# Product-key layers: eight picks from triangular candidate ranges, sum maxima ahead of the first join, gelu's table loaded behind the exponential

## The chip, the cores and the metric

One NeuronCore of one Trainium2 chip runs the whole program in one launch. The metric is device time in microseconds (us) for one execution; lower is better. The engines go by the profile's names: PE is the matrix engine (PEld its weight loads), DVE the vector engine, ACT the scalar engine, POOL the GpSimd engine, SP the queue that issues transfers. Each engine runs its own list of instructions in order and waits on semaphores for the others.

## What is computed

The program is a chain of eight residual layers over 2048 tokens of width 128. Seven stages follow the first one in the kernel: `[mixture, head_attention, mixture, time_mix_attention, product_keys, state_space, product_keys]`. The change touches only `product_keys`, which runs twice, as the fifth and as the last layer. Its part of the reference (8 heads, 32 keys in each of two tables, 8 places kept, 1024 experts):

```python
q = (xn @ w_q.T).reshape(b, n, 2, h, kd).transpose(2, 0, 1, 3, 4)
sim = jnp.einsum('pbnhd,hkpd->pbnhk', q, keys)
s, i = jax.lax.top_k(sim, k)
sx, sy = (s[0], s[1])
ix, iy = (i[0], i[1])
all_scores = (sx[..., :, None] + sy[..., None, :]).reshape(b, n, h, k * k)
all_idx = (ix[..., :, None] * nk + iy[..., None, :]).reshape(b, n, h, k * k)
scores, pk = jax.lax.top_k(all_scores, k)
idx = jnp.take_along_axis(all_idx, pk, axis=-1)
...
o = jnp.einsum('bnd,bnhkd->bnhk', inputs, w_down)
o = jax.nn.gelu(o, approximate=False) * jax.nn.softmax(scores, axis=-1)
return jnp.einsum('bnhk,bnhkd->bnd', o, w_up)
```

`xn` is a normalised copy of the layer's input. The best 8 sums of a head come from two sorted lists of 8, so only sums whose ranks x and y satisfy (x+1)(y+1) <= 8 can be among them; the kernel keeps 20 candidates that cover these.

## The kernel before, in words

`product_keys` (L1632) handles the tokens as 8 pairs of 128-token tiles, `p` = 0 to 7. Every engine's list is written out by hand, one block for each engine, and works on pair p and pair p+1 at the same time.

For pair p+1 the choice of experts goes through these steps (DVE unless said): `sim` on PE (L1703) and `sims_out` on ACT (L1801) give the 2 x 256 similarities of each token tile; `top_keys` takes 32 top-8 maxima (L1959); `top_numbers` finds their indices in two halves of 16 (L1971); POOL's `sums` adds the 20 candidate sums (L1894, written `cand`); `top_sums` takes 16 maxima of them (L1980), then 16 index searches (L1986) and `shifted` for the softmax (L1989). ACT copies the positions to 16-bit numbers (`positions`, L1819) and takes the exponential (`exponentials`, L1824). POOL's `keys` adds the candidates' expert numbers (L1894, written `cand_key`). `pick` turns positions into expert numbers: a comparison of the candidate's number with the position over 20 candidates x 8 places x 16 heads (L1996, into `hit`), a product with the expert numbers (L1999), and a sum over the candidates by four folds (L2005) and a last addition in `experts` (L2013), which also splits the expert number (L2017, L2018) and makes the shares (L2020 to L2025).

`turn` on PE (L1725) transposes the split numbers and shares, ACT's `turned_parts_out` (L1835 to L1837) brings them back as `shareT`, `highT`, `lowT`, and DVE's `low_part` (L2031), `share_rows` (L2036, L2040) and two `one_hot` instructions (L2045) build the operands of `outer`.

For pair p the weighting goes on: `outer` on PE (L1739) is 256 small matmuls in four quarters; ACT copies one part of each quarter (`high_out_of`, L1844), DVE joins it with the other (`join`, L2057, four for each pair, named by half and quarter: join 00, 01, 10, 11), POOL multiplies with the gelu values (`weigh`, L1920, one for each half), and PE's `out` (L1754) multiplies with the expert table. The gelu values come from PE's `activations` (L1712, four groups) and ACT's `gelus` (L1807).

The order on DVE between the two pairs is what the change touches:

```python
one_hot(p, 0)
one_hot(p, 1)
if not last(p):
    top_numbers(p + 1, 0)
join(p, 0, 0)
...
join(p, 0, 1)
if not last(p):
    top_sums(p + 1)
join(p, 1, 0)
if not last(p):
    pick(p + 1)
    experts(p + 1)
join(p, 1, 1)
```

After join 11 come `top_keys(p + 2)` and `low_part(p + 1)`, and then the next pair's `share_rows`. On POOL the order is `sums(p + 1)`, `weigh(p, 0)`, `keys(p + 1)`, `weigh(p, 1)`; on PE `outer`, `sim(p + 2)`, two groups of `activations(p + 1)`, `turn(p + 1)`, the other two groups, `out(p)`.

Of the kernel before, what the change touches and what calls it, by code (L numbers as in the profile page):

```python
# [24 lines left out]
PH, NK = 8, 32  # L25
# [1593 lines left out]
FOLDS = 4  # L1619
# [12 lines left out]
def product_keys(nc, k):  # L1632
# [5 lines left out]
    with ctx:  # L1638
# [53 lines left out]
        with nc.Block() as block:  # L1692
# [82 lines left out]
            def _(e):  # L1775
# [40 lines left out]
                def positions(p):  # L1816
                    wait(e, pos_ready, p + 1)
                    wait(e, hit_ready, p)
# [30 lines left out]
                normalise(0)  # L1849
                normalise(1)  # L1850
                sims_out(0)
# [31 lines left out]
            def _(e):  # L1883
# [50 lines left out]
            def _(e):  # L1934
# [15 lines left out]
                def top_keys(p):  # L1950

                    wait(e, a_used, sim_use(p) + 2)
                    wait(e, cand_ready, p)
                    e.sem_inc(settled, 1)
                    for t in range(2):
                        for w in range(2):
                            for h in range(PH):
                                g = (w * PH + h) * NK
                                i = e.max(tops[:, w, t * PH + h, :], sims[:, t, g:g + NK])  # L1959
                    i.then_inc(tops_ready, 1)  # L1960
# [14 lines left out]
                def top_sums(p):  # L1975
# [5 lines left out]
                    i.then_inc(best_ready, 1)  # L1981
                    wait(e, best_ready, p + 1)
# [9 lines left out]
                def pick(p):  # L1992
# [3 lines left out]
                    e.tensor_tensor(hit[:, :, :, :].rearrange("p c k h -> p c (k h)"), number[:, :, :],  # L1996
                                    across(posf[:, :, :].rearrange("p k h -> p (k h)"), CAND), ALU.is_equal).then_inc(hit_ready, 1)
                    wait(e, hit_ready, p + 1)
                    e.tensor_tensor(hit[:, :, :, :], hit[:, :, :, :],  # L1999
                                    cand_key[:, :, :].unsqueeze(2).broadcast_to([128, CAND, TOPK, 2 * PH]), ALU.mult).then_inc(picked, 1)  # L2000
                    wait(e, picked, p + 1)
                    n, left = 0, CAND
                    while left > 2:
                        half = left // 2
                        e.tensor_tensor(hit[:, 0:half, :, :], hit[:, 0:half, :, :], hit[:, left - half:left, :, :], ALU.add).then_inc(folded, 1)  # L2005
# [159 lines left out]
```

## Time and profile before

| what | value |
|---|---|
| median of 3 runs | 1373.81 us (1367.88 to 1375.77) |
| the profiled execution's own time | 1373.56 us |
| its span, first to last instruction | 1371.8 us |
| mean granted TensorE clock | 0.805 of full speed |
| busy over the span | PE 1088.8 us (79%), DVE 1072.5 us (78%), ACT 631.6 us (46%), POOL 524.5 us (38%) |
| the two product-key stages in the span | about 601 to 890 us and 1072 to 1363 us (its normalisation in front included) |

A row of a timeline gives the start in us from the span's first instruction, the busy time in us, the engine, the line of the kernel, the operation, the tiles it writes and reads, and how many instructions were merged; in brackets stands the idle time of the engine before it and who ended it. The trace calls an index search FIND_INDEX8 with a MATCH_VALUE_LOAD ahead of it, and a top-8 maximum MAX8. Engines overlap, so no engine's busy time is time of the whole. The last chain of waits that the page shows covers only the final store and says nothing about these stages; they are read pair by pair.

### The profile page before, as it was taken

What the parts mean: (1) busy time and instruction counts of PE and PEld (TensorE: products, weight loads), DVE (VectorE), ACT (ScalarE), POOL (GpSimd) and SP (SyncE); (2) the same over time, 40 slices, a digit from 0 to 9 for tenths busy, and PEclk for the clock granted to TensorE, in tenths of its full rate; (3) what the DMA queues carried; (4) which work ended last, traced back from release to release, by engine and by line L of the source; (5) the groups of instructions that cost most, each with busy time, mean ns of one, the idle gap of its engine ahead of it and who ended that gap; (6) DMA issues with size and microseconds to landing.
All of it is one profiled execution on the core that took longest, in us unless ns stands there. A gap on an engine that the chain in (4) does not pass through costs nothing. (4 is left out here: it accounts for less than half of the span.)

```text
span 1371.8 us, 25973 instructions
## 1 busy us (share of the span) xinstructions
PE 1088.8 (79%) x8921; PEld 730.9 (53%) x8921; DVE 1072.5 (78%) x3603; ACT 631.6 (46%) x1048; POOL 524.5 (38%) x459
## 2 busy tenths in 40 slices
PE   6579995788887998543999998866666549999987
PEld 2246762233334774212888878812222148887887
DVE  4649986766617996858999998369999599999981
ACT  4356765144455776433333433165555423444330
POOL 1238994000013995210223222119999113222221
PEclk9789996599998999766666677688999866677775
DMA  7000004213100000000000000000000000000001
GB/s 195 1 0 1 0 1 120 66 31 43 25 1 1 1 1 0 0 0 1 3 2 3 2 2 2 1 0 1 0 0 0 0 1 2 2 2 2 2 2 32
DMA packets 29363, 18.90 MB, mean 14 GB/s; under 512 B 2859, under 2 KB 28220, under 8 KB 29244
## 3 DMA queue, kind: packets, MB, share of 16 engines
q1 hardware_dynamic: 26072, 14.74, 5.1%
q10 hardware_dynamic: 3172, 2.62, 0.6%
q8 instruction: 68, 1.11, 0.3%
q14 instruction: 51, 0.42, 0.1%
HBM read 12.96 MB, written 4.19 MB: 13 GB/s over the span
## 5 line engine op out<-in xcount | busy, mean ns | idle before, releaser
L1739 PE MATMUL psum<-rows,onehot 64*64 64x32 f16 x4096 | 261.5, 296 | 29.6 <-DVE onehot L2045 29.6
L1739 PEld LDWEIGHTS psum<-rows,onehot 64*64 64x64 f16 x4096 | 259.6, 219 | 32.8 <-DVE onehot L2045 32.5
L600 POOL TENSOR_TENSOR hl<-h,hcut 128x512 fp32r<-128x512 f32 x128 | 183.3, 1465 | 47.2 <-DVE hcut L130 47.2
L1920 POOL TENSOR_TENSOR WG<-WG,G 128x1024 f32<-128x1024 f32 x32 | 75.6, 2364 | 246.0 <-DVE WG L2057 246.0
L1433 POOL TENSOR_TENSOR Bu<-Bs,dtu 128x512 f32<-128x512 f32 x64 | 133.9, 2119 | 6.1 <-ACT Bs L1542 5.0
L1844 ACT ACTIVATE high_part_of<-psum 128x512 f32<-128x512 f32 x64 | 38.3, 598 | 206.2 <-PE psum L1739 206.2
L992 ACT ACTIVATE P<-psum 128x1024 f32<-128x1024 f32 x64 | 65.5, 1024 | 100.7 <-PE psum L1039 100.7
L130 DVE TENSOR_SCALAR hcut<-h 128x512 uint32<-128x512 uint32 x128 | 110.1, 901 | 0.0
L680 ACT ACTIVATE h<-psum,smallT 128x512 f32<-128x512 f32 x128 | 85.1, 687 | 38.7 <-PE psum L138 38.6
L1144 DVE TENSOR_REDUCE m<-psum 128x2 f32<-128x512 f32 x128 | 81.2, 684 | 24.1 <-PE psum L1018 21.8
L1598 DVE TENSOR_TENSOR_SCAN h<-Ab,Bu 128x512 f32<-128x512 f32 x64 | 94.9, 1482 | 2.8 <-POOL Bu L1433 2.2
L1712 PE MATMUL psum<-zT,key_inT 128*64 128x128 f32 x1024 | 73.5, 305 | 29.0 <-ACT G L1807 16.4
L1712 PEld LDWEIGHTS psum<-zT,key_inT 128*64 128x64 f32 x1024 | 65.1, 155 | 50.3 <-ACT sims L1801 29.7
L1894 POOL TENSOR_TENSOR cand<-tops 128x128 f32<-128x128 f32 (+1 forms) x64 | 20.3, 348 | 186.0 <-DVE onehot L2045 144.3
L1971 DVE FIND_INDEX8 topi<-tops,sims 128x8 uint32<-128x32 f32 x512 | 83.1, 187 | 0.0
L778 DVE TENSOR_TENSOR h<-psum,h 128x512 f32<-128x512 f32 x128 | 81.9, 680 | 1.4 <-PE psum L628 1.4
L688 ACT ACTIVATE hh<-hcut 128x512 fp32r<-128x512 f32 x128 | 73.7, 623 | 15.1 <-DVE hcut L130 15.1
L2057 DVE TENSOR_TENSOR WG<-psum,high_part_of 128x512 f32<-128x512 f32 x64 | 44.1, 688 | 40.1 <-ACT high_part_of L1844 40.1
L1018 PE MATMUL psum<-slots 48*128 48x256 bf16 x256 | 53.4, 323 | 27.5 <-DVE m L1144 19.0
L1054 PE MATMUL psum<-P,Vh 128*32 128x256 f32 x512 | 71.6, 403 | 3.9 <-ACT P L992 2.9
L2045 DVE TENSOR_TENSOR onehot<-low_no,lowT 128x4096 f16<-128x4096 f16 x32 | 71.8, 2284 | 0.0
L1754 PE MATMUL psum<-WG,key_out 64*128 64x128 f32 x1024 | 65.8, 287 | 5.4 <-POOL WG L1920 5.4
(295 smaller groups left out, 2311.5 us busy)
## 6 DMA issues: line engine op xcount, KB each, us to landing
slots<-attention_parts SPq DMA_DIRECT2D x32, 96.0 KB
attention_parts<-parts ACTq DMA_DIRECT2D x18, 128.0 KB, 3.7
slots<-attention_parts SPq DMA_DIRECT2D x32, 64.0 KB
xin<-in_L_attn_a_x_dram SPq DMA_DIRECT2D x4, 256.0 KB, 4.3
w<-in_L_ffn_w_dram SPq DMA_DIRECT2D x1, 1024.0 KB, 5.4
key_out<-in_L_ffn_key_out_dram SPq DMA_DIRECT2D x2, 512.0 KB
slots<-attention_parts SPq DMA_DIRECT2D x32, 32.0 KB
out_dram<-xout SPq DMA_DIRECT2D x4, 256.0 KB, 2.7
```

Of the source, the lines that this page charges most:

```text
L130: return e.tensor_scalar(dst.bitcast(U32), src.bitcast(U32), CUT, CUT, ALU.logical_shift_right, ALU.logical_shift_left)
L600: e.tensor_tensor(hl[:, x % 4, s, :], h[:, x % 4, s, :], hcut[:, x % 4, s, :], ALU.subtract).then_inc(low_ready, 1)
L680: e.activation(h[:, x % 4, s, :], k.bank[j % 4][:, :], ACT.Relu, bias=k.b1[:, j:j + 1]).then_inc(h_ready, 1)
L688: e.activation(hh[:, x % 4, s, :], hcut[:, x % 4, s, :], ACT.Copy).then_inc(hh_ready, 1)
L778: e.tensor_tensor(h[:, x % 4, s, :], k.bank[W0 + x % 2][:, :], h[:, x % 4, s, :], ALU.mult).then_inc(hw_ready, 1)
L1144: e.tensor_reduce(m[:, g // 8, h:h + 2], k.bank[g % 2].rearrange("p (a t) -> p a t", a=2), AX.X, ALU.max)\
L1433: e.tensor_tensor(Bu[:, c, :], Bs[:, c, :], dtu[:, chunk(c)], ALU.mult).then_inc(bu_ready, 1)
L1598: e.tensor_tensor_scan(h[:, c, :], Ab[:, c, :], Bu[:, c, :], 0.0, ALU.mult, ALU.add).then_inc(h_ready, 1)
L1712: mm = e.matmul(k.bank[A0 + t % 2][r * LOW:(r + 1) * LOW, j * 128:(j + 1) * 128], k.key_inT[:, (4 * t + j) * LOW:(4 * t + j + 1) * LOW], k ...
L1739: mm = e.matmul(k.psum[half, O0 + n // 16, (n % 16) * 2 * HI:(n % 16 + 1) * 2 * HI], onehot[half, a, :, n], rows[half, :, :, a * OW + n], ...
L1920: e.tensor_tensor(WG[:, :, half], WG[:, :, half], G[:, p % 2, :, half], ALU.mult).then_inc(wg_ready, 1)
L1971: i = e.max_index(topi[:, w, t * PH + h, :], tops[:, w, t * PH + h, :], sims[:, t, g:g + NK])
```

## The change

Five edits in `product_keys`:

1. `pick` works on two groups of places. Place 0 is always candidate 0, so its expert number is copied. Places 1 to 3 look at candidates 1 to 14, places 4 to 7 at candidates 1 to 19. Comparison, product and first fold become two instructions each; three folds over all seven places follow.
2. The 16 maxima of the candidate sums (now `top_sums`) stand ahead of join 00; the 16 index searches (now `top_positions`) stand ahead of join 10.
3. ACT loads gelu's table right behind the exponential (`preload_act_table`).
4. At the stage's start ACT copies the first pair's similarities before it normalises the second pair, and `top_keys` waits for each token tile by itself.
5. `top_keys(1)` is cut in two: one half stays before the first `low_part`, the other goes between the two `one_hot` of pair 0.

POOL's `keys` waits for the copy and last addition of the pair before, since the copy reads `cand_key` after the product.

```diff
-FOLDS = 4
+FOLDS = 5
+PICKS = (((1, 4), 15), ((4, TOPK), 20))
+PICK_LEFT = 10
...
                 def exponentials(p):
...
                     e.activation(ex[:, :, :], shifted[:, :, :], ACT.Exp).then_inc(ex_ready, 1)
+                    e.preload_act_table(ACT.Gelu)
...
                 normalise(0)
+                sims_out(0)
                 normalise(1)
-                sims_out(0)
...
                 def keys(p):
                     wait(e, topf_ready, 2 * p + 2)
-                    wait(e, picked, p)
+                    wait(e, expert_i_ready, 2 * p)
...
-                def top_keys(p):
+                def top_keys(p, t):
-                    wait(e, a_used, sim_use(p) + 2)
-                    wait(e, cand_ready, p)
+                    wait(e, a_used, sim_use(p) + t + 1)
+                    if t == 0:
+                        wait(e, cand_ready, p)
...
                     i.then_inc(best_ready, 1)
+                def top_positions(p):
                     wait(e, best_ready, p + 1)
...
+                    for (k0, k1), end in PICKS:
+                        e.tensor_tensor(hit[:, 1:end, k0:k1, :].rearrange("p c k h -> p c (k h)"), number[:, 1:end, k0 * 2 * PH:k1 * 2 * PH],
+                                        across(posf[:, k0:k1, :].rearrange("p k h -> p (k h)"), end - 1), ALU.is_equal).then_inc(hit_ready, 1)
+                    wait(e, hit_ready, len(PICKS) * (p + 1))
...
+                    for (k0, k1), end in PICKS:
+                        e.tensor_tensor(hit[:, 1:end - PICK_LEFT, k0:k1, :], hit[:, 1:end - PICK_LEFT, k0:k1, :],
+                                        hit[:, PICK_LEFT + 1:end, k0:k1, :], ALU.add).then_inc(folded, 1)
...
+                    e.tensor_copy(expert_of[:, 0, :], cand_key[:, 0, :]).then_inc(expert_i_ready, 1)
...
                     one_hot(p, 0)
+                    if p == 0:
+                        top_keys(1, 1)
                     one_hot(p, 1)
                     if not last(p):
                         top_numbers(p + 1, 0)
+                        top_sums(p + 1)
                     join(p, 0, 0)
...
                     join(p, 0, 1)
                     if not last(p):
-                        top_sums(p + 1)
+                        top_positions(p + 1)
                     join(p, 1, 0)
```

The list of DVE in a pair, from its first `one_hot` to its third join, before:

```order
L2045 TENSOR_TENSOR onehot<-low_no,lowT 128x4096 x2
L1971 MAX_INDEX topi<-tops,sims 128x8 x16
L2057 TENSOR_TENSOR WG<-psum,high_part_of 128x16x32
L1971 MAX_INDEX topi<-tops,sims 128x8 x16
L2057 TENSOR_TENSOR WG<-psum,high_part_of 128x16x32
L1980 MAX best<-cand 128x8 x16
L1986 MAX_INDEX pos<-best,cand 128x8 x16
L1989 TENSOR_TENSOR shifted<-best 128x128
L2057 TENSOR_TENSOR WG<-psum,high_part_of 128x16x32
```

And with the change:

```order
L2060 TENSOR_TENSOR onehot<-low_no,lowT 128x4096 x2
L1975 MAX_INDEX topi<-tops,sims 128x8 x16
L1984 MAX best<-cand 128x8 x16
L2072 TENSOR_TENSOR WG<-psum,high_part_of 128x16x32
L1975 MAX_INDEX topi<-tops,sims 128x8 x16
L2072 TENSOR_TENSOR WG<-psum,high_part_of 128x16x32
L1993 MAX_INDEX pos<-best,cand 128x8 x16
L1996 TENSOR_TENSOR shifted<-best 128x128
L2072 TENSOR_TENSOR WG<-psum,high_part_of 128x16x32
```

The 16 maxima moved past the first join, the second half of the index searches and the second join; the third join's neighbours are otherwise the same.

The list of DVE behind that, `pick` and the last addition, before:

```order
L1996 TENSOR_TENSOR hit<-number,posf 128x2560
L1999 TENSOR_TENSOR hit<-hit,cand_key 128x2560
L2005 TENSOR_TENSOR hit<-hit 128x1280
L2005 TENSOR_TENSOR hit<-hit 128x640
L2005 TENSOR_TENSOR hit<-hit 128x256
L2005 TENSOR_TENSOR hit<-hit 128x128
L2013 TENSOR_TENSOR expert_i<-hit 128x8x16
```

And with the change:

```order
L2004 TENSOR_TENSOR hit<-number,posf 128x14x48
L2004 TENSOR_TENSOR hit<-number,posf 128x19x64
L2008 TENSOR_TENSOR hit<-hit,cand_key 128x14x48
L2008 TENSOR_TENSOR hit<-hit,cand_key 128x19x64
L2012 TENSOR_TENSOR hit<-hit 128x4x48
L2012 TENSOR_TENSOR hit<-hit 128x9x64
L2018 TENSOR_TENSOR hit<-hit 128x5x112
L2018 TENSOR_TENSOR hit<-hit 128x2x112
L2018 TENSOR_TENSOR hit<-hit 128x112
L2026 CAST expert_i<-cand_key 128x16
L2028 TENSOR_TENSOR expert_i<-hit 128x7x16
```

Seven instructions became eleven, over fewer elements, and their rows are now cut out of a wider tile.

## Rows read from the trace of the kernel before

**Rows 1.** Busy time by window: us; PE, PEld, DVE, ACT, POOL (instructions); clock; DMA
```profile
711.00:742.00 31.00, 28.68 (x399) 25.56 (x399) 29.46 (x168) 11.64 (x23) 7.55 (x10) 0.72 0.01 2
```

**Rows 2.** Timeline of DVE in one pair, from its first one_hot to the next pair's
```profile
708.85 4.49 DVE L2045 TENSOR_TENSOR onehot<-low_no,lowT 128x4096 f16<-128x4096 f16 x2
...
716.16 0.69 DVE L2057 TENSOR_TENSOR WG<-psum,high_part_of 128x512 f32<-128x512 f32 x1 [0.24 <-ACT high_part_of L1844]
...
720.12 0.69 DVE L2057 TENSOR_TENSOR WG<-psum,high_part_of 128x512 f32<-128x512 f32 x1 [0.68 <-ACT high_part_of L1844]
720.73 1.38 DVE L1980 MAX8 best<-cand 128x8 f32<-128x20 f32 x16
...
725.58 1.49 DVE L1996 TENSOR_TENSOR hit<-number,posf 128x2560 f16<-128x2560 f16 x1
...
730.69 0.39 DVE L2013 TENSOR_TENSOR expert_i<-hit 128x128 uint32<-128x128 f16 x1
...
732.81 3.06 DVE L1959 MAX8 tops<-sims 128x8 f32<-128x32 f32 x32
735.78 0.28 DVE L2031 TENSOR_TENSOR shareT<-psum,shareT 128x128 f16<-128x128 f32 x1
...
739.43 4.49 DVE L2045 TENSOR_TENSOR onehot<-low_no,lowT 128x4096 f16<-128x4096 f16 x2
```

**Rows 3.** Groups of DVE by form, 600 to 900 us: busy us, mean ns
```profile
L1999 DVE TENSOR_TENSOR hit<-hit,cand_key 128x2560 f16<-128x2560 f16 x8 | 11.9, 1492 | 0.3
...
L2005 DVE TENSOR_TENSOR hit<-hit 128x128 f16<-128x128 f16 x8 | 1.8, 226 | 0.3
```

**Rows 4.** Timeline of PE in the same pair, from the end of outer
```profile
727.46 3.42 PE L1703 MATMUL psum<-M,xn 128*128 128x512 f32 x4
...
732.99 0.27 PE L1725 MATMUL psum<-ident,share 128*128 128x128 f32 x1
734.27 1.97 PE L1712 MATMUL psum<-zT,key_inT 128*64 128x128 f32 x32 [1.01 <-ACT G L1807]
...
741.77 16.34 PE L1739 MATMUL psum<-rows,onehot 64*64 64x32 f16 x256 [1.12 <-DVE onehot L2045]
```

**Rows 5.** Timeline of ACT in the same pair
```profile
723.53 0.60 ACT L1844 ACTIVATE high_part_of<-psum 128x512 f32<-128x512 f32 x1 [3.05 <-PE psum L1739]
724.80 0.75 ACT L1819 ACTIVATE posf<-pos 128x128 f16<-128x128 uint32 x1 [0.67 <-DVE pos L1986]
...
732.33 1.28 ACT L1807 ACT_TABLE_LOAD   x1
...
734.91 0.31 ACT L1837 ACTIVATE lowT<-psum 128x128 f16<-128x128 f32 x1
```

**Rows 6.** Timeline of POOL in the same pair
```profile
713.41 1.27 POOL L1894 TENSOR_TENSOR cand<-tops 128x128 f32<-128x128 f32 x4 [8.61 <-DVE onehot L2045]
720.96 2.38 POOL L1920 TENSOR_TENSOR WG<-WG,G 128x1024 f32<-128x1024 f32 x1 [6.27 <-DVE WG L2057]
723.29 1.59 POOL L1894 TENSOR_TENSOR cand_key<-topf 128x128 f16<-128x128 f16 x4
```

**Rows 7.** Timelines of PE and DVE at the stage's start
```profile
615.56 3.75 PE L1703 MATMUL psum<-M,xn 128*128 128x512 f32 x4 [5.88 <-ACT xn L1787]
...
621.05 3.07 DVE L1959 MAX8 tops<-sims 128x8 f32<-128x32 f32 x32 [6.27 <-ACT sims L1801]
```

**Rows 8.** Timelines of DVE and PE around the last pair
```profile
857.19 0.29 DVE L2031 TENSOR_TENSOR shareT<-psum,shareT 128x128 f16<-128x128 f32 x1 [1.98 <-ACT lowT L1837]
...
864.14 16.35 PE L1739 MATMUL psum<-rows,onehot 64*64 64x32 f16 x256
```

**Rows 9.** Busy time by window behind a usual sim, columns as in rows 1
```profile
730.80:732.70 1.90, 1.90 (x33) 1.73 (x32) 1.80 (x7) 1.76 (x4) 0.00 (x0) 1.00 0.00 0
```

**Rows 10.** Timeline of PE behind outer, first pair of the second stage
```profile
1137.47 3.78 PE L1703 MATMUL psum<-M,xn 128*128 128x512 f32 x4
1141.18 3.04 PE L1712 MATMUL psum<-zT,key_inT 128*64 128x128 f32 x32
```

More of the change, by code:

```diff
@@ L1948, in _ @@
                 e.wait_ge(bn, 5)
-                def top_keys(p):
-                    wait(e, a_used, sim_use(p) + 2)
-                    wait(e, cand_ready, p)
+                def top_keys(p, t):
+                    wait(e, a_used, sim_use(p) + t + 1)
+                    if t == 0:
+                        wait(e, cand_ready, p)
                     e.sem_inc(settled, 1)
[L1955 to L1960, printed above, removed]
+                    for w in range(2):
+                        for h in range(PH):
+                            g = (w * PH + h) * NK
+                            i = e.max(tops[:, w, t * PH + h, :], sims[:, t, g:g + NK])
+                    if t == 1:
+                        i.then_inc(tops_ready, 1)
                 def top_numbers(p, t):
@@ L1995, in pick @@
                     wait(e, cand_key_ready, p + 1)
[L1996 to L2000, printed above, removed]
@@ L2001, in pick @@
-                    wait(e, picked, p + 1)
-                    n, left = 0, CAND
+                    for (k0, k1), end in PICKS:
[3 more added lines that the diff above has]
+                    for (k0, k1), end in PICKS:
+                        e.tensor_tensor(hit[:, 1:end, k0:k1, :], hit[:, 1:end, k0:k1, :],
+                                        cand_key[:, 1:end, :].unsqueeze(2).broadcast_to([128, end - 1, k1 - k0, 2 * PH]), ALU.mult).then_inc(picked, 1)
@@ L2003, in pick @@
+                    wait(e, picked, len(PICKS) * (p + 1))
+                    for (k0, k1), end in PICKS:
+                        e.tensor_tensor(hit[:, 1:end - PICK_LEFT, k0:k1, :], hit[:, 1:end - PICK_LEFT, k0:k1, :],
+                                        hit[:, PICK_LEFT + 1:end, k0:k1, :], ALU.add).then_inc(folded, 1)
+                    n, left = len(PICKS), PICK_LEFT
                     while left > 2:
+                        wait(e, folded, FOLDS * p + n)
                         half = left // 2
-                        e.tensor_tensor(hit[:, 0:half, :, :], hit[:, 0:half, :, :], hit[:, left - half:left, :, :], ALU.add).then_inc(folded, 1)
+                        e.tensor_tensor(hit[:, 1:1 + half, 1:TOPK, :], hit[:, 1:1 + half, 1:TOPK, :],
+                                        hit[:, 1 + left - half:1 + left, 1:TOPK, :], ALU.add).then_inc(folded, 1)
@@ L2059, in join @@
                                     high_part_of[:, q, :, :], ALU.add).then_inc(joined, 1)
-                top_keys(0)
+                top_keys(0, 0)
+                top_keys(0, 1)
                 top_numbers(0, 0)
@@ L2068, in _ @@
                 experts(0)
-                top_keys(1)
+                top_keys(1, 0)
                 low_part(0)
@@ L2088, in _ @@
                     if not last(p, 2):
-                        top_keys(p + 2)
+                        top_keys(p + 2, 0)
+                        top_keys(p + 2, 1)
                     if not last(p):
```

9 lines of the change are left out of this document (5 added, 4 removed).

## The prediction

> **What bounds the kernel now.** I read the page's busy shares first: PE and DVE are both near 80% over the span, which decides nothing, so I went to the stage that the change touches, by windows. In a product-key window of 31 us DVE is busy for 29.46 us, PE for 28.68 us, ACT and POOL for less than half [rows 1]. DVE leads, and PE is close behind: a gain on DVE can only be about as large as PE's slack. Next the timelines of one pair. DVE starts its one_hot at 708.85 us and again at 739.43 us, so a pair takes 30.58 us [rows 2]. In it DVE waits only 0.24 and 0.68 us, both ahead of a join, for the copy of an outer quarter; nowhere else does a row of DVE show a wait over 0.2 us. PE waits 1.01 us for the gelu copies and 1.12 us for the one_hot [rows 4]. So each pair is paced by DVE's own list, and what is to be seen is where DVE's next list has holes, and how soon PE's chain takes over. All sums below are against the profiled execution's own 1373.56 us, which is within 0.3 us of the median of the three runs, 1373.81 us.
>
> **Part 1: the cheaper pick.** Two forms of the same 16-bit operation give its price: 1492 ns for 2560 elements and 226 ns for 128 [rows 3], a line of 159 ns + 0.52 ns for each element. Two of them without a wait between overlap by 0.09 us: two of 4096 take 4.49 us where the line says 4.58 [rows 2]. Before, pick takes 730.69 - 725.58 = 5.11 us to the last addition [rows 2]. With the change the comparison has 14 x 48 = 672 and 19 x 64 = 1216 elements: 0.51 + 0.79 us, less 0.09, and 0.04 to the dependent next, 1.25 us; the product the same; the folds of 192, 576, 560, 224 and 112 elements take 0.26, 0.46, 0.45, 0.28 and 0.22 us, less one overlap, with four hand-overs of 0.04: 1.74 us. The copy of 16 elements has no row of its own: nothing, if it fits into the hand-over behind the last fold, and at most the 0.23 us of the 128-element row; I take 0.05, since it depends on no fold. Together 4.29 us, a gain of 0.8 to 0.85; I take **0.85 us a pair** (0.65 with the dearest copy).
>
> **Part 2: the maxima ahead of join 00.** DVE reaches that point at 715.92 us (716.16 less its wait), when POOL's sums are there since 713.41 + 1.27 = 714.68 [rows 2, 6]: no new wait. The 16 maxima take 1.38, so join 00 starts at 717.2 instead of 716.16. Who waits for it? PE's third quarter needs it only at about 719.4, four quarters of 16.34 us ending every 4.1 us [rows 4]: hidden. The second half of the index searches ran from 716.77 to 719.44, 2.67 us; now it ends at 720.5, behind the quarter's copy, so the 0.68 us wait is filled and join 01 is 0.35 us late. Queued behind join 01 is POOL: weigh started 0.84 us after it, and weigh and keys end 3.92 us after that (720.96 to 724.88) [rows 6]. So keys ends at 725.2, and pick, which needs it, starts at 725.25 instead of 725.58. DVE's index searches would be done at 723.6; it then waits 0.55 us for the third quarter's copy (723.53 + 0.60 [rows 5]) ahead of join 10 and 0.4 us for keys. The positions' copy behind that quarter's copy ends at 724.8: not the last. So the move takes two holes away and opens two others; it is worth **0.35 us a pair**, bounded by 0 (POOL a little slower) and by 0.8 (the positions' copy as the last).
>
> **Part 3: the table.** The load ahead of gelu takes 1.28 us at 732.33, between split and gelu [rows 5]. It now stands behind the exponential, where it ends about 0.15 us after the fourth quarter's copy could start; that copy's join is DVE's only after pick, 2 us later: nothing. For a middle pair the load is not on DVE's path now: lowT ends at 735.22 and DVE asks at 735.78. With DVE 1.2 us earlier, at 734.58, it would be; without the load lowT is there at 733.95, behind the transpose that ends at 733.26 [rows 2, 4, 5]. So the early load keeps the gain of parts 1 and 2, and leaves 0.6 us of slack. PE could start the next outer 1.01 + 1.12 us earlier, at 739.64, and the one_hot would be done at about 740.4: DVE still paces. **1.2 us a pair.** In the last pair, where no top_keys follows, DVE did wait 1.98 us for lowT, and outer then started without waiting for DVE [rows 8]; there split is 1.2 us and the load 1.28 us earlier, of which PE's own list passes on what it idled: I take **2.3 us**, between 1.2 and 2.5.
>
> **Part 4: the start.** sim(0) takes 3.75 us from 615.56 for two tiles, so the first is there at 617.45, copied 0.6 us later (such a copy's time [rows 5]) at 618.1, and DVE starts 16 maxima of 1.49 us there; the second is copied at 619.95, where now both are at 620.9 [rows 7]. The maxima end at 621.6 instead of 624.1: **2.5 us**. Normalising the second pair comes 0.5 us later, and its sims had been held by the same copies. One pick (0.85) and half a top_keys (1.49, half of 2.97 [rows 2]) less make the first one_hot 4.84 us earlier; the 1.49 us come back between the first pair's two one_hot, and with them that pair's keys and pick.
>
> **Sum.** A stage gains 4.84 - 1.49 + 6 x 1.2 + 2.3 = 12.85 us, two stages 25.7 us.
>
> **The clock** takes some back. Behind outer the sim usually takes 3.42 us and two groups 1.97 us [rows 4], the groups at a granted clock of 1.00, which is 2.4 GHz [rows 9]; in the first pair of the second stage the two took 3.78 and 3.04 us [rows 10], as the clock rose only within the groups: the transpose is 1.45 us late. Before, the other eleven of the twelve pairs with a sim were like the first, and DVE hid the one. Now 0.6 us is hidden and 0.85 us is paid. Nothing in the rows ties the return to the pair, so a pair of another length meets it elsewhere. The cost is between 0 and 12 x 0.85 = 10.2 us; I take a quarter, 2.5 us, for the one late pair of twelve and the new spacing. That leaves 23.2 us: **1350 us.**
>
> The Trainium skill's page "TensorE: Matmul & The Clock Gate" (Part 1: The HAM clock gate) says that the chip's watch on PE's activity runs free of the kernel, so that the place of the change of clock varies with where the work lands. The twelve pairs mostly agree with each other, which speaks for a small share here; by that rule a share of the 10.2 us is to be paid, the second rival.
>
> **Rivals.**
> - *The clock returns late in nearly every pair.* For: one pair of the trace does it, and PE's idle times change. Against: the other eleven. 25.7 - 10.2 = 15.5 us, 1358 us. It decides from the point at which the transpose is over 0.6 us late.
> - *The cut rows run at half speed (slower).* The operands are now runs of 48, 64 or 112 out of 128. The nearest row at the other rate is the join, 0.69 us for 512 elements of 32 bits, 1.04 ns an element [rows 2]. The new instructions have 5440 elements a pair, so 0.52 ns more is 2.8 us: a pair becomes 1.6 us longer, the first one_hot is only 2.0 us earlier, the last pair 0.7 us late: 9.8 us a stage, 19.6 in all, 1393 us. The gain is gone from 0.30 ns an element on (12.85 us over 8 picks). Against: the product already reads its numbers in short repeated runs, and takes the same 1492 ns.
> - *POOL holds the pair.* Its two steps now run beside the index searches. If they stretch from 3.97 to over 5.2 us, pick starts so late that a pair stays at 30.58; only start and last pair gain, 4.4 us a stage: 1365 us. For: keys becomes the last wait. Against: POOL's rows hold their length.
> - *The instructions of a group don't overlap.* The page "VectorE: DVE Perf Modes" (The DRAIN you can't avoid) of the Trainium skill says that the next vector instruction starts only when the pipeline is empty, and asks for few instructions. As a mechanism: three overlaps of 0.09 us a pick are lost, 0.27 x 16 = 4.3 us, 1354 us. The two one_hot, 0.09 us short of twice one [rows 2], speak against it.
>
> **Numbers.** Chances: forecast 0.71, late clock 0.15, POOL 0.06, half speed 0.05, no overlap 0.03. The range reaches from 1342 (no clock cost, pick at its other bound, and half of the 0.6% by which the three runs differ) to 1361 (late clock and the same spread); the cases at 1365 and 1393 and tails stay out. About 0.5%, 7 us, is what a measurement here can tell from no change. Forecast, late clock, no overlap and half of the POOL case are faster by more: 0.92; the other half is the same, 0.03; half speed is slower, 0.05.
>
> **What would show it.** The comparison's two forms at about 0.51 and 0.79 us; no wait ahead of joins 00 and 01, about 0.5 us ahead of join 10 and 0.4 us ahead of pick, with cand_key as its releaser; one_hot to one_hot in 29.4 us; no table load between split and gelu, and no 1.98 us wait in the last pair; the first one_hot 4.8 us after a stage's start earlier than now. It would be wrong if a cut form took over 1 ns an element, if a pair stayed above 30 us, or if PE's sim and groups were late in most pairs.

## The result, and the profile after

| | before | changed |
|---|---|---|
| median | 1373.86 us of 4 runs (1367.88 to 1375.77) | 1352.74 us of 4 runs (1350.92 to 1353.88) |
| profiled execution, its span | 1373.56, 1371.8 us | 1352.63, 1350.8 us |
| ratio | | 0.9852, 95% interval 0.982 to 0.9884 |

The kernel is 1.5% faster, 21.1 us by the medians and 21.0 us by the spans. The forecast was 1350 us in a range from 1342 to 1361. By the prediction's terms, both stages together, with the differences read at the same instruction of each trace (us):

| term | forecast | measured |
|---|---|---|
| stage's first sim to the first one_hot | 9.68 | 8.91 (32.09 to 28.19, 32.09 to 27.08) |
| six pairs of a stage, with the 1.49 given back, were every pair DVE's | 11.42 | 13.2 |
| the clock | -2.5 | -4.6 |
| last pair, seventh one_hot to last outer | 4.6 | 4.2 (32.97 to 30.89, 32.99 to 30.89) |
| sum | 23.2 | 21.7 |
| everything else, which the change does not touch | 0 | -0.7 |

The second and third line are separated as follows: six pairs took 183.52 and 183.83 us and now take 179.20 and 179.51, which is 8.64 less in all. With pairs of 29.27 us, the shortest one seen, behind a first pair of 30.72, they would take 177.07 a stage, 13.2 less in all; the difference is 4.6.

The windows of DVE's new pair come first, the same view as [rows 1]: a stretch of 31 us, then sim and the two groups behind it in a pair in which the clock is late, then the same two in a pair in which it is not. The number before the last two is the granted clock, the share of PE's full speed that PE was given.

```profile
701.00:732.00 31.00, 30.60 (x417) 27.19 (x415) 29.04 (x172) 11.79 (x23) 7.64 (x10) 0.72 0.01 2
719.60:723.30 3.70, 3.70 (x8) 1.17 (x6) 3.46 (x14) 1.44 (x3) 0.00 (x0) 0.50 0.00 0
723.30:726.30 3.00, 3.00 (x34) 2.83 (x34) 3.00 (x30) 2.00 (x5) 2.38 (x1) 0.66 0.00 0
749.70:753.10 3.40, 3.40 (x8) 1.21 (x6) 3.11 (x13) 1.47 (x3) 0.00 (x0) 0.57 0.01 2
753.10:755.10 2.00, 2.00 (x34) 1.83 (x34) 2.00 (x17) 1.89 (x5) 1.10 (x1) 1.00 0.00 0
```

PE is busy for 30.60 of 31 us where it was 28.68 [rows 1], and DVE for 29.04: in this stretch, nearly all of it one late pair, the engine that leads has changed. The granted clock during sim is 0.50, 1.2 GHz; in the second case it comes back to 1.00, 2.4 GHz, within the sim, in the first only within the groups.

DVE's timeline of one pair, the answer to [rows 2]:

```profile
700.97 4.49 DVE L2060 TENSOR_TENSOR onehot<-low_no,lowT 128x4096 f16<-128x4096 f16 x2
...
707.96 1.37 DVE L1984 MAX8 best<-cand 128x8 f32<-128x20 f32 x16
709.25 0.67 DVE L2072 TENSOR_TENSOR WG<-psum,high_part_of 128x512 f32<-128x512 f32 x1
...
716.28 0.69 DVE L2072 TENSOR_TENSOR WG<-psum,high_part_of 128x512 f32<-128x512 f32 x1 [0.53 <-ACT high_part_of L1847]
...
717.34 1.21 DVE L2004 TENSOR_TENSOR hit<-number,posf 128x672 f16<-128x672 f16 x2 [0.37 <-POOL cand_key L1897]
...
721.53 0.36 DVE L2028 TENSOR_TENSOR expert_i<-hit 128x112 uint32<-128x112 f16 x1
...
723.62 3.06 DVE L1962 MAX8 tops<-sims 128x8 f32<-128x32 f32 x32
727.43 0.29 DVE L2046 TENSOR_TENSOR shareT<-psum,shareT 128x128 f16<-128x128 f32 x1 [0.75 <-ACT lowT L1840]
...
731.09 4.48 DVE L2060 TENSOR_TENSOR onehot<-low_no,lowT 128x4096 f16<-128x4096 f16 x2
```

The pair takes 731.09 - 700.97 = 30.12 us, hardly less than the 30.58 before. The holes ahead of joins 00 and 01 [rows 2] are gone; 0.53 us ahead of join 10 and 0.37 us ahead of pick, with cand_key as the releaser, are new, as forecast; pick to the last addition takes 721.53 - 717.34 = 4.19 us. The hole that was not forecast for an ordinary pair is 0.75 us for lowT.

DVE's groups by form, 600 to 900 us, give the price of cut rows (busy us, mean ns; then the idle time before them):

```profile
L2004 DVE TENSOR_TENSOR hit<-number,posf 128x1216 f16<-128x1216 f16 x8 | 6.3, 784 | 0.0
L2004 DVE TENSOR_TENSOR hit<-number,posf 128x672 f16<-128x672 f16 x8 | 4.1, 508 | 3.9 <-POOL cand_key L1897 3.1 <-ACT posf L1821 0.8
...
L2018 DVE TENSOR_TENSOR hit<-hit 128x112 f16<-128x112 f16 x8 | 1.7, 217 | 0.3
```

They lie on the line of [rows 3]: 159 + 0.52 x 1216 is 791 ns, and 672 elements give 508.

PE's timeline behind outer in that pair, and in the next but one, the answer to [rows 4]:

```profile
719.58 3.78 PE L1705 MATMUL psum<-M,xn 128*128 128x512 f32 x4
723.29 2.95 PE L1714 MATMUL psum<-zT,key_inT 128*64 128x128 f32 x32
...
726.45 0.27 PE L1727 MATMUL psum<-ident,share 128*128 128x128 f32 x1
...
733.43 16.35 PE L1741 MATMUL psum<-rows,onehot 64*64 64x32 f16 x256 [0.40 <-DVE onehot L2060]
749.71 3.43 PE L1705 MATMUL psum<-M,xn 128*128 128x512 f32 x4
753.06 1.97 PE L1714 MATMUL psum<-zT,key_inT 128*64 128x128 f32 x32
```

Of the twelve pairs with a sim, ten show the slow form. The two groups' time and the length of the pair, in the order of the program, stage 1 and stage 2:

| pair | 0 | 1 | 2 | 3 | 4 | 5 |
|---|---|---|---|---|---|---|
| two groups, us | 2.30, 2.46 | 2.38, 2.54 | 2.95, 3.03 | 1.97, 1.97 | 2.27, 2.32 | 2.89, 2.92 |
| one_hot to one_hot, us | 30.72, 30.73 | 29.55, 29.71 | 30.12, 30.21 | 29.31, 29.27 | 29.44, 29.50 | 30.06, 30.09 |

From pair 1 on, a late pair is 27.17 us longer than its two groups take, within 0.02 us in all eight of them: PE sets it. The two on-time pairs stand at 29.3, where DVE does. The engines take turns, and PE takes over once the two groups take longer than 29.27 - 27.17 = 2.10 us. Pair 0 carries the other half of top_keys, and DVE sets it.

ACT shows the table load in its new place, behind the exponential, and lowT behind the transpose:

```profile
718.57 1.28 ACT L1827 ACT_TABLE_LOAD   x1
719.86 0.60 ACT L1847 ACTIVATE high_part_of<-psum 128x512 f32<-128x512 f32 x1
...
727.10 0.30 ACT L1840 ACTIVATE lowT<-psum 128x128 f16<-128x128 f32 x1
```

lowT starts 727.10 - 726.72 = 0.38 us after the end of the last transpose, where it was 1.65 us (734.91 - 733.26, [rows 4, 5]).

The start of a stage on DVE, the answer to [rows 7], from its first maxima to the second one_hot:

```profile
615.32 3.30 DVE L1962 MAX8 tops<-sims 128x8 f32<-128x32 f32 x32 [3.59 <-ACT sims L1803]
...
634.59 1.58 DVE L1962 MAX8 tops<-sims 128x8 f32<-128x32 f32 x16
637.03 0.29 DVE L2046 TENSOR_TENSOR shareT<-psum,shareT 128x128 f16<-128x128 f32 x1 [0.86 <-ACT lowT L1840]
...
642.90 1.58 DVE L1962 MAX8 tops<-sims 128x8 f32<-128x32 f32 x16
644.39 2.27 DVE L2060 TENSOR_TENSOR onehot<-low_no,lowT 128x4096 f16<-128x4096 f16 x1
```

Last, DVE around the last pair, the answer to [rows 8]:

```profile
843.33 0.29 DVE L2046 TENSOR_TENSOR shareT<-psum,shareT 128x128 f16<-128x128 f32 x1 [0.70 <-ACT lowT L1840]
843.53 2.67 DVE L2051 TENSOR_TENSOR at_high<-number,highT 128x2048 f16<-128x2048 f16 x1
846.24 2.29 DVE L2055 TENSOR_TENSOR rows<-at_high,shareT 128x4096 f16<-128x4096 f16 x1
```

The wait for lowT is down from 1.98 us to 0.70, but `at_high` takes 2.67 us, where its usual 1.21 us in the other pairs of this trace is less than half of that. What POOL does beside it:

```profile
842.77 2.36 POOL L1923 TENSOR_TENSOR WG<-WG,G 128x1024 f32<-128x1024 f32 x1 [6.61 <-DVE WG L2072]
```

So two questions are left for experiments: whether PE's late chain is what is still paid in the middle pairs, and whether POOL's product makes `at_high` longer.

### The profile page after: what moved, and what is told of

The parts are those of the page before. It is cut to its first block and busy times, and to the rows that moved or that the text cites. A ratio compares the mean times of both kernels' runs of the same rounds, so it can differ in the third digit from the quotient of the medians.

```text
span 1350.8 us, 26037 instructions
## 1 busy us (share of the span) xinstructions
PE 1093.2 (81%) x8921; PEld 733.4 (54%) x8921; DVE 1062.6 (79%) x3667; ACT 633.5 (47%) x1048; POOL 522.2 (39%) x459
## 3 DMA queue, kind: packets, MB, share of 16 engines
HBM read 12.96 MB, written 4.19 MB: 13 GB/s over the span
## 5 line engine op out<-in xcount | busy, mean ns | idle before, releaser
L1433 POOL TENSOR_TENSOR Bu<-Bs,dtu 128x512 f32<-128x512 f32 x64 | 130.2, 2059 | 12.4 <-ACT Bs L1542 11.2
L1714 PE MATMUL psum<-zT,key_inT 128*64 128x128 f32 x1024 | 77.3, 314 | 15.6 <-ACT sims L1803 11.6
L1714 PEld LDWEIGHTS psum<-zT,key_inT 128*64 128x64 f32 x1024 | 69.1, 163 | 37.9 <-ACT sims L1803 30.7
L1486 PE MATMUL psum<-hc,ident 128*128 128x512 f32 x128 | 70.4, 632 | 1.6 <-DVE hc L1602 1.6
```

Source lines behind the costliest of these rows:

```text
L1433: e.tensor_tensor(Bu[:, c, :], Bs[:, c, :], dtu[:, chunk(c)], ALU.mult).then_inc(bu_ready, 1)
L1714: mm = e.matmul(k.bank[A0 + t % 2][r * LOW:(r + 1) * LOW, j * 128:(j + 1) * 128], k.key_inT[:, (4 * t + j) * LOW:(4 * t + j + 1) * LOW], k ...
```

## The experiments

**Theory A**, formed on the trace above: the terms are real and add up; what limits the changed kernel is a pair whose length is the longer of DVE's list (29.27 us) and PE's chain of outer, sim, two groups, turn and lowT (27.17 us + the two groups). **Theory B**, the rival in each run, says that the part in question is worth nothing, or that the loss is somewhere else. The expectations name them.

### Each edit undone

In the first, `pick` and `FOLDS` are those of before, the rest is the change:

```diff
-FOLDS = 5
-PICKS = (((1, 4), 15), ((4, TOPK), 20))
+FOLDS = 4
...
-                    wait(e, expert_i_ready, 2 * p)
+                    wait(e, picked, p)
```

> The changed kernel with the old pick (20 candidates for all 8 places, four folds); the other four edits stay. Theory A (two limits take turns in a pair: DVE's list, 29.3 us, where the clock returns early, and PE's chain from outer to lowT, up to 30.1 us, where it returns late): the pick's 0.87 us count in full only where DVE's list leads, so a pair becomes 30.2 us everywhere against a mean of 29.8 now; with the first one_hot 0.9 us later and the last pair 0.9 us longer the time is 1353 + 9 = about 1362 us. Theory B (DVE's list alone): 16 picks by 0.87 us, about 1367 us. Theory C (the pick is hidden behind the late clock): 1353 to 1355 us.

Measured: 1360.52 us (1357.9 to 1363.58), 0.9933 [0.9911, 0.9955] of before. From the second pair on every pair takes 30.19 to 30.21 us, 0.93 more than DVE's 29.27. A pick is worth 0.93 us on DVE. In time it is 7.8 us by the medians, and not 16 x 0.93, since the longer list of DVE hides PE's late chain: no pair behind the first is longer than the others. (This run and the next three stand beside a kernel before of 1370.95 us, the change's own series beside 1373.86; by the ratios each of their differences is up to 3.3 us larger. The parts of the program that no edit touches take 870.2 to 876.7 us in the traces of these runs. So a second price is read in the traces, from a stage's first sim to its last outer, both stages together: 497.5 us before, 475.8 with the change, and 485.9 here, 10.2 more.)

In the second, the maxima go back behind join 01:

```diff
                         top_numbers(p + 1, 0)
-                        top_sums(p + 1)
                     join(p, 0, 0)
...
+                        top_sums(p + 1)
                         top_positions(p + 1)
                     join(p, 1, 0)
```

> The changed kernel with the 16 maxima of the sums back behind join 01. Theory A (the move only trades holes, since pick waits for POOL's keys): DVE waits 0.24 and 0.68 us ahead of joins 00 and 01 again, the 0.5 and 0.4 us ahead of join 10 and pick go, pick starts 0.35 us later behind the first one_hot, and only the pairs with an early clock pay it: +1 to +4 us, about 1355 us. Theory B (the holes ahead of the joins were all gain): 0.9 us a pair, +11 us, 1364 us.

Measured: 1354.0 us (1351.9 to 1354.31), 0.9879 [0.9861, 0.9897]. DVE's shortest pair is 29.64 us, 0.37 more than with the move. In time it is 1.3 us, and 0.9 in the two stages of the trace, less than these runs can tell from nothing: most of the 0.37 lies in pairs that PE sets anyway.

In the third, gelu's table is loaded where gelu needs it:

```diff
-                    e.preload_act_table(ACT.Gelu)
```

> The changed kernel without the early load of gelu's table, which then stands between split and gelu. Theory A (lowT is now the last wait in many pairs, so the load is on the path): lowT 0.4 to 0.7 us later for DVE in each middle pair, 12 pairs, +6 us, and up to 1 us in each last pair: about 1359 us. Theory B (the load is hidden, as it was in the middle pairs of the kernel before): +0 to +2 us, 1354 us.

Measured: 1360.3 us (1358.52 to 1361.21), 0.9922 [0.9902, 0.9942]. The middle pairs are 30.42 to 30.68 us. Of DVE's group `shareT` over the whole program, busy time, mean, and the wait before it:

```profile
L2045 DVE TENSOR_TENSOR shareT<-psum,shareT 128x128 f16<-128x128 f32 x16 | 4.6, 290 | 15.7 <-ACT lowT L1839 15.7
```

DVE waits 15.7 us for lowT without the early load, and 6.0 us with it. But the last pair takes 28.56 and 28.57 us to its last one_hot, as with the load (28.55): there POOL's product is nearly over by the end of the wait for lowT, and `at_high` then takes 1.39 us. DVE and PE of the last pair:

```profile
850.24 1.39 DVE L2050 TENSOR_TENSOR at_high<-number,highT 128x2048 f16<-128x2048 f16 x1
```

```profile
856.22 16.34 PE L1741 MATMUL psum<-rows,onehot 64*64 64x32 f16 x256 [0.78 <-DVE onehot L2059]
```

From the seventh one_hot (825.32) to this last outer are 30.90 us, 30.91 in the second stage, where the change has 30.89: in the last pair the other four edits alone give the whole gain. By the medians the early load is worth 7.6 us, and nothing of it comes from the last pairs. In the traces the two stages are 8.0 us longer.

In the fourth, the stage's start has the old order and top_keys waits for both tiles; the cut of top_keys in two stays:

```diff
-                sims_out(0)
                 normalise(1)
+                sims_out(0)
...
-                    wait(e, a_used, sim_use(p) + t + 1)
+                    wait(e, a_used, sim_use(p) + 2)
```

> The changed kernel with the old start: ACT normalises the second pair before it copies the first similarities, and DVE waits for both token tiles. Theory A: the first one_hot of a stage comes 2.5 us later and nothing gives it back, two stages, +5 us: 1358 us. Theory B (the start is hidden behind PE's activations, which wait for the second copies): +0 to +2 us, 1354 us.

Measured: 1357.94 us (1354.69 to 1359.13), 0.9899 [0.9877, 0.9921]: 5.2 us for two stages, as the 2.5 us a stage of part 4. In the traces the two stages are 6.1 us longer, 5.1 of it ahead of their first one_hot.

The other half of part 4, top_keys(1) cut in two, is undone in the next:

```diff
                 top_keys(1, 0)
+                top_keys(1, 1)
                 low_part(0)
...
-                    if p == 0:
-                        top_keys(1, 1)
```

> The changed kernel with both halves of the second pair's top_keys ahead of the first low_part, as before. Theory A (half of the 1.49 us was hidden there anyway, behind the 0.86 us wait for lowT, and in pair 0 it isn't hidden): the first one_hot comes 0.6 us later and pair 0 takes 29.4 to 29.9 instead of 30.7 us: 0 to -2 us, about 1352 us. Theory B (the cut was a gain, as its place suggests): +1.2 us a stage, 1355 us.

Measured: 1352.63 us (1351.33 to 1357.33), 0.9868 [0.9837, 0.99], the time of the change to 0.1 us. The first pair takes 29.28 us in place of 30.72. What the cut gives ahead of the first one_hot, it takes back behind it, and in the first stage a part of what it gives goes into the 0.86 us wait for lowT shown above.

### Taking the rest of the wait away

If PE's late chain is what the middle pairs still pay, `turn` ahead of the two groups must bring them to DVE's length, whatever the clock does. ACT then splits its copies, so that `split` goes between the two tiles' similarities and lowT ahead of gelu:

```diff
+                        if not last(p, 2):
+                            turn(p + 1)
                         activations(p + 1, (0, 1))
-                        turn(p + 1)
+                        if last(p, 2):
+                            turn(p + 1)
                         activations(p + 1, (2, 3))
...
-                        sims_out(p + 2)
+                        sims_out(p + 2, (0,))
+                    if not last(p):
+                        split_out(p + 1)
+                    if not last(p, 2):
+                        sims_out(p + 2, (1,))
...
-                        split_out(p + 1)
-                        gelus(p + 1, (0, 1))
+                        if last(p, 2):
+                            gelus(p + 1, (0, 1))
                         turned_parts_out(p + 1)
+                        if not last(p, 2):
+                            gelus(p + 1, (0, 1))
```

> The changed kernel with the transpose moved, in all pairs but the last, ahead of both gelu groups on PE, with split copied between the two similarities on ACT and the transposed parts copied ahead of gelu. Theory A (in late-clock pairs the chain outer, sim, two groups, transpose, lowT sets the pair): DVE's wait for lowT disappears from the middle pairs. What is late next is PE's own list, which takes 29.7 us in a late pair against DVE's 29.3, so the longest pairs shrink only from 30.1 to about 29.8: -1 to -3 us, about 1351 us. Theory B (the late pairs are long for another reason, POOL or DVE): the pairs stay at 29.3 to 30.1 and the time at 1353 us.

Measured: 1349.37 us (1345.64 to 1351.82), 0.984 [0.9813, 0.9867]. PE of one pair of this kernel:

```profile
718.89 3.78 PE L1705 MATMUL psum<-M,xn 128*128 128x512 f32 x4
722.50 0.66 PE L1727 MATMUL psum<-ident,split 128*128 128x128 f32 x2
722.95 0.42 PE L1727 MATMUL psum<-ident,share 128*128 128x128 f32 x1
723.30 4.54 PE L1714 MATMUL psum<-zT,key_inT 128*64 128x128 f32 x64
```

The clock is as late as it was: sim takes 3.78 us, and even the transpose runs slowly (0.42 us where it was 0.27). But the pair around it takes 29.27 us, as do seven of the ten middle pairs within 0.03, and DVE waits for lowT in none of the ten. The other three are 29.44, 29.48 and 30.00 us; ahead of the longest PE's list ran through from its groups into outer without a wait, so that outer came late and DVE waited for its quarters instead. What most middle pairs had lost was the late chain ahead of turn; a clock that is late enough still costs, by another way. The two stages are 3.2 us shorter in the traces than with the change, as expected; the executions do not show it by themselves, since the intervals of the two ratios overlap.

The other new hole, 0.37 us for cand_key, goes if pick's comparison, which does not read it, stands ahead of the wait:

```diff
                     wait(e, posf_ready, p + 1)
-                    wait(e, cand_key_ready, p + 1)
...
                     wait(e, hit_ready, len(PICKS) * (p + 1))
+                    wait(e, cand_key_ready, p + 1)
```

> The changed kernel with pick's wait for POOL's keys moved behind the comparison, which doesn't read them. Theory A: the 0.37 us wait ahead of pick goes; pairs with an early clock become 28.95 us, late ones stay at up to 30.1 us, since lowT is their last wait: -1 to -3 us, about 1351 us. Theory B (pick's start sets every pair): 0.37 us in 14 pairs, -5 us, 1348 us.

Measured: 1351.47 us (1349.16 to 1353.3), 0.9853 [0.9824, 0.9881], not to be told from the change. The on-time pairs are 28.90 us, 0.37 shorter, but the late ones are 29.5 to 30.2 as before, and DVE waits 9.2 us for lowT in all. A shorter list of DVE meets PE's chain, as A has it. The two stages of the trace are 4.4 us shorter than with the change, more than A's 3; a part of that is that four of the ten middle pairs are on time here and two there.

Both together, with join 11 of the last pair moved between pick and the last addition, so that POOL's product might start before `at_high`:

```diff
                         pick(p + 1)
+                        if last(p, 2):
+                            join(p, 1, 1)
                         experts(p + 1)
-                    join(p, 1, 1)
+                    if not last(p, 2) or last(p):
+                        join(p, 1, 1)
```

> The changed kernel with the two edits (transpose ahead of the gelu groups, comparison ahead of the wait for keys) and, in the pair before the last, join 11 between pick and the last addition, so that POOL's weigh is nearly over when at_high runs. Theory A: pairs of 28.95 us where the clock is early and up to 29.8 us where it is late; at_high of the last pair falls from 2.67 to under 1.6 us and the last pair from 28.55 to about 28 us: -4 to -7 us, about 1347 us. Theory B (at_high is long there for a reason of its own, not POOL): at_high stays at 2.67 us, and the time at about 1350 us.

Measured: 1346.17 us (1344.02 to 1347.04), 0.9813 [0.9788, 0.9838]. Middle pairs are 28.89 to 28.95 us in eight of ten, and the two stages 9.8 us shorter than with the change. The last part missed: `at_high` took 2.00 us where less than 1.6 was expected, since POOL's product waits for the shares as well and not for join 11 alone.

### What makes `at_high` long

The table load alone in the kernel before brings lowT earlier in the last pair, and nothing else there:

```diff
+                    e.preload_act_table(ACT.Gelu)
```

> The kernel before with the early load of gelu's table alone. Theory A (a vector instruction with two inputs in SBUF stands still while POOL's product of WG and G runs): the middle pairs stay at 30.58 us, since DVE's list paces them; in the last pair lowT comes 1.3 us earlier, but at_high then stands until the product ends, takes about 2.7 instead of 1.40 us, and the last pair stays at 29.9 us: about 1371 to 1373 us, as the kernel before. Theory B (at_high doesn't depend on POOL): at_high 1.2 to 1.4 us, last pairs of 28.6 us, 2.6 us less in all.

Measured in a single run: 1368.47 us, beside 1371.26 (1367.57 to 1371.77) for the kernel before, and inside its spread. All pairs are as before, the last one 29.86 us too. DVE and then POOL in it:

```profile
852.79 0.29 DVE L2032 TENSOR_TENSOR shareT<-psum,shareT 128x128 f16<-128x128 f32 x1 [0.70 <-ACT lowT L1838]
853.00 2.68 DVE L2037 TENSOR_TENSOR at_high<-number,highT 128x2048 f16<-128x2048 f16 x1
```

```profile
852.23 2.36 POOL L1921 TENSOR_TENSOR WG<-WG,G 128x1024 f32<-128x1024 f32 x1 [8.15 <-DVE WG L2058]
```

In the kernel before, the same two rows of the last pair are these, in one timeline of each engine:

```profile
857.40 1.40 DVE L2036 TENSOR_TENSOR at_high<-number,highT 128x2048 f16<-128x2048 f16 x1
```

```profile
855.36 2.36 POOL L1920 TENSOR_TENSOR WG<-WG,G 128x1024 f32<-128x1024 f32 x1 [8.14 <-DVE WG L2057]
```

The wait for lowT falls from 1.98 us [rows 8] to 0.70, 1.28 less, and `at_high` is 1.28 us longer. It ends 1.08 and 1.09 us after POOL's product (858.80 after 857.72, 855.68 after 854.59). The same holds in the last pairs of every kernel here but the next one: in these 24 rows `at_high` takes 1.38 to 2.68 us, and in each it ends 1.08 or 1.09 us after POOL's product. So the early load by itself gives DVE's list nothing at the last pair.

The last outer does gain. From the seventh one_hot to it are 32.20 us, where it was 32.97. Before, outer followed out without a wait for DVE [rows 8], behind a second pair of gelu groups that waited 0.99 us for a gelu copy and ran slowly. PE before, and then in this run:

```profile
856.21 3.27 PE L1712 MATMUL psum<-zT,key_inT 128*64 128x128 f32 x32 [0.99 <-ACT G L1807]
```

```profile
852.03 1.97 PE L1712 MATMUL psum<-zT,key_inT 128*64 128x128 f32 x32
...
860.25 16.34 PE L1739 MATMUL psum<-rows,onehot 64*64 64x32 f16 x256 [1.77 <-DVE onehot L2046]
```

With the load PE is early there and waits 1.77 us for DVE's one_hot, so the gain ends where DVE's list begins to count.

If it is POOL, the same must happen in every pair in which join 11 comes so late that POOL's product runs beside `at_high`:

```diff
-                    join(p, 1, 1)
                     if not last(p, 2):
                         top_keys(p + 2, 0)
                         top_keys(p + 2, 1)
                     if not last(p):
                         low_part(p + 1)
+                    join(p, 1, 1)
```

> The changed kernel with join 11 behind low_part, right ahead of at_high, so that POOL's product runs beside at_high and the product for rows in every pair. Theory A (the vector instruction stands while POOL's product runs): at_high takes 3.0 to 3.6 us in all pairs that have a next one, against 1.21, pairs of about 31.5 to 32 us, 1353 + 14 x 2.2 = about 1383 us. Theory B (at_high was long in the last pair for another reason): at_high stays at 1.2 us in the middle pairs, and the time within 5 us of 1353.

Measured in a single run: 1395.18 us, and pairs of 32.3 to 33.9 us. DVE and then POOL in one pair:

```profile
697.14 1.22 DVE L2051 TENSOR_TENSOR at_high<-number,highT 128x2048 f16<-128x2048 f16 x1
698.39 4.31 DVE L2055 TENSOR_TENSOR rows<-at_high,shareT 128x4096 f16<-128x4096 f16 x1
```

```profile
697.37 3.19 POOL L1923 TENSOR_TENSOR WG<-WG,G 128x1024 f32<-128x1024 f32 x1 [10.94 <-DVE WG L2072]
```

The expectation was wrong in its detail: `at_high`, which started first, keeps its 1.22 us, and POOL's product is 3.19 us in place of 2.36. The next instruction, `rows`, takes 4.31 us in place of 2.29. It ends at 702.70, 2.14 us after POOL's product (697.37 + 3.19 = 700.56), which is its own length less 0.15. `at_high` in the changed kernel ended at 846.20, 1.07 us after POOL's product at 845.13 (1.08 before rounding), its own length less 0.14. So whichever of the two starts first runs undisturbed, and the other makes hardly any headway until it is done. The page "SBUF — State Buffer" (SBUF: two separate sides) of the Trainium skill says this: an exclusive lock, held for a whole instruction by whoever starts first, between a DVE instruction with two SBUF inputs and a POOL instruction that reads SBUF. Both traces agree.

The pairs grow by more than the lock's 2.0 us on `rows`. PE's `out` now waits for POOL's later product, 2.44 us in most pairs, and in the pairs over 33 us outer starts late, straight behind an `out` of 5.4 to 5.5 us in place of 3.84.

### A version that beats both

The kernel with turn first, the early comparison and the moved join, and top_keys(1) whole again, in the place that the run without the cut gave it:

```diff
                 top_keys(1, 0)
+                top_keys(1, 1)
                 low_part(0)
```

> The version with all three later edits, and with both halves of the second pair's top_keys ahead of the first low_part. Theory A (as in the run that moved only these): the first one_hot 0.6 us later, pair 0 28.9 instead of 30.0 us: 0 to -1.5 us against the same version with the cut, about 1345 us. Theory B: the cut is worth its 1.49 us where PE's list is no longer behind lowT: +1 to +2 us, 1348 us.

Measured: 1343.01 us (1340.89 to 1345.5), 0.9804 [0.9782, 0.9826] of before; its slowest run is faster than the fastest of the change. Against the kernel before on the same chip it gains 28.3 us, the change 21.1; the two ratios' intervals overlap by a little (0.9782 to 0.9826, and 0.982 to 0.9884). The two stages of its trace are 8.0 us shorter than with the change. Pair 0 takes 28.92 us in place of 30.00, as A has it. But the first one_hot of the two stages comes 1.0 and 1.8 us later, and the two stages are 1.8 us longer in the trace than with the cut. With the two ratios' intervals overlapping, whether the whole top_keys gains anything here is not shown. DVE of the pair from 698.97 to 728.46, 29.49 us, and PE of the same:

```profile
714.88 0.69 DVE L2081 TENSOR_TENSOR WG<-psum,high_part_of 128x512 f32<-128x512 f32 x1 [0.69 <-ACT high_part_of L1850]
715.56 1.21 DVE L2012 TENSOR_TENSOR hit<-number,posf 128x672 f16<-128x672 f16 x2
...
721.84 3.06 DVE L1971 MAX8 tops<-sims 128x8 f32<-128x32 f32 x32
724.80 0.29 DVE L2055 TENSOR_TENSOR shareT<-psum,shareT 128x128 f16<-128x128 f32 x1
```

```profile
698.13 3.84 PE L1756 MATMUL psum<-WG,key_out 64*128 64x128 f32 x64
701.90 16.35 PE L1741 MATMUL psum<-rows,onehot 64*64 64x32 f16 x256
```

Neither lowT nor cand_key is waited for. Middle pairs are 28.90 to 29.49 us. In this one, the longest, outer follows out without a wait, 2.93 us after the first one_hot's start, so PE still takes a turn, at a shorter pair than in the change; DVE's wait ahead of join 10 is one place where it shows.

## Why the prediction was right, and where it was off

- **The total, right, and in part by luck.** 1350 us was forecast and 1352.7 measured. But the six pairs gained 1.8 us more than forecast and the clock took 2.1 us more, and these errors nearly cancel. Two of the prediction's three signs of being wrong came: six of the twelve pairs stayed above 30 us, and PE's sim and groups were late in ten. So the step "DVE still paces" failed in eight of the ten middle pairs, where PE's chain sets the length.
- **Part 1, right.** Pick was forecast at 4.29 us and 0.85 us gained; it takes 4.19 us, and undone it costs 0.93 us a pair. The cut rows keep the rate of [rows 3], so the half-speed rival falls, and the pairs of instructions of a form overlap (two comparisons of 508 and 784 ns take 1.21 us), so the fourth falls too.
- **Part 2, right.** 0.35 us was forecast and 0.37 us measured on DVE, with both new holes where they were put (0.53 and 0.37 for 0.55 and 0.4). As time it is smaller, since PE sets most pairs.
- **Part 3, right in the middle pairs**: the load keeps what the other edits gain there, as DVE's 15.7 us of waits without it show; the 0.6 us of slack held only where the clock is on time. In the **last pair** the sum was near (2.08 and 2.10 for 2.3) by luck, and a step in it was wrong: the load's 1.28 us were put among the gains there, but on DVE they are all lost to the lock with POOL's product. The run without the load shows where the gain comes from, since its last outer stands as early (30.90 us for 30.89). DVE's one_hot comes 1.3 us earlier, what pick and maxima are worth together (0.93 + 0.37), and PE's list, which ended 0.77 us later than DVE's before, no longer does. The collision stood in the trace before, as an `at_high` of 1.40 us for 1.21, and I did not read that row.
- **Part 4, right in size** (8.91 for 9.68). The maxima end 2.45 us earlier from the stage's sim on, for the 2.5 forecast. For the 4.84 us of a stage the first gained 3.90 and the second 5.01: a wait of 0.86 us for lowT behind the first half of top_keys, which only the first stage has, was left out.
- **POOL holds the pair**: no. Its keys are the last wait, but product and keys together take 717.23 - 713.23 = 4.00 us, where they took 3.92.
- **The clock, mis-sized.** The step was "a quarter" of 10.2 us: the like of three pairs in twelve paid at 0.85 us. Ten are late, eight of them pay, and by the line above (their groups less 2.10 us) they pay 0.17 to 0.93 us, 0.56 on the mean. I took the number of late pairs from a kernel whose pairs nearly all had one length, and the price from the one late row that I had [rows 10], which proved one of the latest. The other eleven were not alike either: in the first stage of the trace before sim took 3.30, 3.36, 3.42, 3.49, 3.56 and 3.63 us from pair to pair, so the place of the clock's return was already moving there. The rival of a late clock had the number nearly right and the price too high; the cost was 4.6 us, for the forecast's 2.5 and the rival's 10.2.
- Of the rest of the distance to 1350 us, 0.7 us lies in stages that the change leaves alone; by position they differ by up to 4.4 us between the two traces, in both directions (the first stage starts 4.42 us earlier, the stage between takes 3.28 us more, both stages' normalisation in front together 2.2 us more).

## What to carry to other kernels

When one engine leads by 1 or 2 us a pass, cost its cut only up to the chain of the next engine, and read that chain in every pass and not in one: here a late clock made its length vary by 1 us. Put what the leading engine waits for ahead of what nobody waits for; moving the transposes ahead of the gelu groups, which changes no work, brought most middle pairs back to DVE's length. And before an early start is counted, look at what runs on POOL at the new time beside a DVE instruction with two SBUF inputs.

## What the runs showed of the hardware

- DVE and POOL kept each other out for whole instructions: `at_high` 1.21 to 2.68 us and `rows` 2.29 to 4.31 us beside POOL's product, and that product 2.36 to 3.19 us behind an `at_high` that had started first. The row of the held instruction gets longer, and shows no wait. DVE instructions with one SBUF input were not held: 32 maxima took 3.06 us beside the product (723.62, where POOL's row starts at 723.85), and `shareT`, from PSUM and SBUF, 0.29 us beside it at 843.33.
- After an outer of 256 small matmuls in which PE is busy throughout, the granted clock was 0.50, and where it came back to 1.00 varied from within sim to 2 us deep in the groups (two groups of 1.97 to 3.03 us; a mean clock of 0.66 over the 3.00 us from 723.30), in nearly the same order in both stages. What sets that place was not found out.
- A table load held up the next ACT instruction by no more than itself: 718.57 + 1.28 = 719.85, and the copy behind it starts at 719.86.
